# L1 distances of an attention head: part of the features summed on GpSimd, VectorE's running sum in PSUM

**Profile.** The page is one execution under the profiler, slowest core; times in us unless marked ns, Lnnn a source line. Parts: engine busy times, 40 slices in busy tenths (PEclk is TensorE's granted clock), DMA queues, the critical chain, the costliest instruction groups (busy, mean ns, idle before and its releaser), DMA issues. The chain is left out here.

```text
span 16082.6 us, 319050 instructions
## 1 busy us (share of the span) xinstructions
PE 15104.0 (94%) x114688; PEld 13640.3 (85%) x114688; DVE 13141.6 (82%) x17114; ACT 12666.7 (79%) x14868; POOL 521.2 (3%) x740
## 2 busy tenths in 40 slices
PE   8998789999999999999999999999999978999499
PEld 6876489999999999999999999999888867666366
DVE  3444689999999999999999999999888889555444
ACT  3323389999999999999999999999777778788222
POOL 0000300000000000000000000000000000000200
PEclk9999799999999999999999999999999999899699
DMA  2001422212202212213212221222100044000300
GB/s 92 15 32 43 135 77 90 73 60 93 98 33 95 95 33 97 93 35 103 88 45 93 85 79 61 82 82 64 35 23 24 24 165 186 22 23 6 107 28 27
DMA packets 738591, 1102.76 MB, mean 69 GB/s; under 512 B 90272, under 2 KB 615776, under 8 KB 729648
## 3 DMA queue, kind: packets, MB, share of 16 engines
q1 hardware_dynamic: 627120, 693.05, 13.1%
q0 software_dynamic: 111104, 405.00, 7.6%
HBM read 709.48 MB, written 388.43 MB: 68 GB/s over the span
## 5 line engine op out<-in xcount | busy, mean ns | idle before, releaser
L1439 ACT ACTIVATE distances_diff<-distances_q,distances_ks 128x1024 f32<-128x1024 f32 x8704 | 9100.4, 1142 | 229.3 <-PE distances_d_ps L1400 149.0
L1400 PE MATMUL distances_d_ps<-ident,distances_diff 128*128 128x128 f32 x69632 | 8007.1, 274 | 80.4 <-issue 45.9
L1400 PEld LDWEIGHTS distances_d_ps<-ident,distances_diff 128*128 128x128 f32 x69632 | 7671.8, 142 | 251.8 <-ACT distances_diff L1439 170.9
L1492 DVE SCALAR_TENSOR_TENSOR distances_acc<-distances_q,distances_ks,distances_acc 128x1024 f32<-128x1024 f32 x6144 | 7475.2, 1279 | 2.5 <-DMA distances_q<-rows 2.5
L1400 PE MATMUL distances_d_ps<-ident,distances_larger 128*128 128x128 f32 x8192 | 1076.2, 275 | 93.8 <-DVE distances_larger L1483 93.5
L853 DVE TENSOR_TENSOR l_t<-l_t_ps,l_t 128x512 fp32r<-128x512 f32 x1024 | 690.3, 687 | 501.6 <-ACT l_t L906 498.2
L1400 PEld LDWEIGHTS distances_d_ps<-ident,distances_larger 128*128 128x128 f32 x8192 | 936.4, 142 | 101.6 <-DVE distances_larger L1483 101.5
L386 PE MATMUL attend_o_ps<-attend_v,attend_t 128*128 128x256 f32 x4096 | 957.4, 379 | 0.0
L1483 DVE TENSOR_SCALAR distances_larger<-distances_q,distances_ks 128x1024 f32<-128x1024 f32 x1024 | 773.7, 756 | 210.2 <-DMA distances_q<-rows 210.2
L906 ACT CAST products_t<-products_t_ps 128x512 fp32r<-128x512 f32 x1024 | 595.4, 582 | 441.9 <-PE products_t_ps L759 369.6
L853 DVE TENSOR_TENSOR products_t<-products_t_ps,products_t 128x512 fp32r<-128x512 f32 x1024 | 699.1, 688 | 281.5 <-ACT products_t L906 273.7
(11 more groups left out here) (181 smaller groups left out, 13929.2 us busy)
## 6 DMA issues: line engine op xcount, KB each, us to landing
distances_q<-rows POOLq DMA_DIRECT2D x64, 4096.0 KB, 26.2
dist<-distances_d SPq DMA_DIRECT2D x256, 1024.0 KB, 4.6
distances_d<-dist SPq DMA_DIRECT2D x128, 1024.0 KB, 5.3
l_s<-dist SPq DMA_DIRECT2D x32, 4096.0 KB, 12.2
parts<-project_sT POOLq DMA_DIRECT2D x64, 576.0 KB, 4.4
distances_ks<-ks SPq DMA_DIRECT2D x256, 132.0 KB, 2.2
v<-project_v POOLq DMA_DIRECT2D x64, 256.0 KB, 2.8
products_k<-parts SPq DMA_DIRECT2D x32, 512.0 KB, 4.3
```

The costliest lines, as they stand in the source:

```text
L1400: mm = pe.matmul(d_ps[:, par, j, t * P:(t + 1) * P], src[:, t * P:(t + 1) * P], ident[:, :], is_transpose=True, start=start and t * P % BA ...
L1439: act.activation(diff[:, (par * n_abs + n) % TURN, :], q_sb[:, e, :], ACT.Abs, bias=ks_sb[:, par, j, minus_k:minus_k + 1], scale=0.5).then ...
L1492: dve.scalar_tensor_tensor(sums, q, k2, sums, ALU.max, ALU.add).then_inc(acc_done, 1)
```

**Starting point.**

- median of three runs: 16082.64 us
- span of the profiled execution: 16082.6 us
- TensorE busy: 15104.0 us (94%)
- VectorE busy: 13141.6 us (82%)
- ScalarE busy: 12666.7 us (79%)
- GpSimd busy: 521.2 us (3%)

**Task.**

```python
def _l1(q, k, v):
    d = jnp.sum(jnp.abs(q[:, :, None, :] - k[:, None, :, :]), axis=-1)
    return jnp.einsum('bnm,bme->bne', jax.nn.softmax(-d, axis=-1), v)
```

**Modification.** GpSimd sums the first five (even key tiles) or four (odd ones) of the 32 features into p_acc: a maximum with k for each, and an add for each but the first. ScalarE takes 15 or 16 features. VectorE takes twelve: six "front" steps and six "back" steps; the first front step reads p_acc and writes to m_ps in PSUM, the others read and write m_ps, and the last back step writes to acc in SBUF. The back steps of one key tile alternate with the front steps of the next. The plain maxima and their transposes are gone. One key tile is worked at a time, each with its own half of d_ps and of m_ps; keys, p_acc and results have four buffers. A feature that changes sides between even and odd tiles is computed on ScalarE as Relu(q - 2k) in place of Abs, for which project1 writes two more columns of keys. Query rows are loaded by ScalarE's queue in six parts, and GpSimd's by its own. Semaphores are freed from stage to stage.

The pieces below are in the order of the functions of GpSimd, TensorE and VectorE.

```diff
-KS = 2 * E + 4
+KS = 2 * E + 5
+MINUS_2K = 2 * E + 3
...
-ON_SCALAR, ON_MAX = 17, 2
...
+POOL_E = [range(0, 5), range(0, 4)]
+SCALAR_E = [range(5, 20), range(4, 20)]
+FRONT_E, BACK_E = range(20, 26), range(26, 32)
+SHARED_E = FIRST_ROW = 4
+ROWS = [(4, 8), (8, 12), (12, 16), (16, 20), (20, 26), (26, 32)]
+FRONT_ROWS, BACK_ROWS, BACK_AFTER = 4, 5, 2
...
+        p_acc = a.sb("p_acc", [P, RING, QW])
+        p_max = a.sb("p_max", [P, 3, QW])
-        acc = a.sb("acc", [P, 2, KT, QW])
+        acc = a.sb("acc", [P, 2, QW])
...
-        d_ps = a.ps("d_ps", [P, 2, KT, QW])
+        d_ps = a.ps("d_ps", [P, 2, QW])
+        m_ps = a.ps("m_ps", [P, 2, QW])
...
+            def tile(h, half, j, u):
...
+                def larger(n):
+                    pool.tensor_scalar(p_max[:, n % 3, :], pq_sb[:, n, :], BIG, k2[n], ALU.min, ALU.max
+                                       ).then_inc(max_done, 1)
+                def add(n):
+                    pool.wait_ge(max_done, MAXES * g + maxes_before[u] + n)
+                    pool.wait_ge(sum_done, 1 + SUMS * g + sums_before[u] + n)
+                    pool.tensor_tensor(p_acc[:, u, :], p_acc[:, u, :], p_max[:, n % 3, :], ALU.add
+                                       ).then_inc(sum_done, 1)
...
+                pool.wait_ge(chain, CHAIN0 + CHAIN * h + PERIOD * (RING * j + u) - (RING * PERIOD - 1))
...
+                first.then_inc(sum_done, 1)
+                larger(1)
+                for n in range(2, len(k2)):
+                    larger(n)
+                    add(n - 1)
+                add(len(k2) - 1)
...
+                for n in range(len(abs_of[u])):
+                    if n == LATE:
+                        pe.wait_ge(chain, CHAIN0 + CHAIN * h + n_front + PERIOD * t)
+                        turn(1 - u % 2, acc[:, 1 - u % 2, :], False, True).then_inc(d_ready, 1)
+                    at = abs_before[u] + n
+                    pe.wait_ge(abs_done, ABS * g + at + 1)
+                    turn(u % 2, diff[:, at % TURN, :], n == 0, False).then_inc(turned, 1)
...
+            def step(at, row, e, src, dst, before):
+                i, half, j, u = at
+                dve.wait_ge(chain, CHAIN0 + CHAIN * (2 * i + half) + before)
+                k2 = ks_sb[:, u, half * HALF_E + e:half * HALF_E + e + 1]
+                dve.scalar_tensor_tensor(dst, row, k2, src, ALU.max, ALU.add).then_inc(chain, 1)
+            def front(at, n, before):
...
+                    dve.wait_ge(sum_done, 1 + SUMS * g + sums_before[u + 1])
+                step(at, q_sb[:, e - FIRST_ROW, :], e, m_ps[:, u % 2, :] if n else p_acc[:, u, :], m_ps[:, u % 2, :],
+                     before)
+            def back(at, n, before):
...
+                step(at, q_sb[:, e - FIRST_ROW, :], e, m_ps[:, u % 2, :], (acc if last else m_ps)[:, u % 2, :], before)
...
+            def period(i, half, j, u, before, then):
+                done = n_front + PERIOD * (RING * j + u)
+                for n in range(n_front):
+                    front((i, half, *then), n, done + 2 * n - 1 if n else 0 if before else done)
...
+                    back((i, half, j, u), n, done + 2 * n)
+                take(before or (i, half, *((j, u - 1) if u else (j - 1, RING - 1))))
```

More of the change, by code:

```diff
@@ L67 @@
 HALF_E = E // 2
-ON_SCALAR, ON_MAX = 17, 2
[L69 to L72, removed]
+POOL_E = [range(0, 5), range(0, 4)]
[4 more added lines that the diff above has]
+FRONT_ROWS, BACK_ROWS, BACK_AFTER = 4, 5, 2
 class Place:
     def __init__(self, nc, ctx, stage):
-        self.nc, self.ctx, self.stage = nc, ctx, stage
+        self.nc, self.ctx, self.stage, self.sems = nc, ctx, stage, []
     def sb(self, name, shape, dtype=F32):
@@ L85, in ps, with block @@
         return self.ctx.enter_context(self.nc.psum_tensor(f"{self.stage}_{name}", shape, F32))
+    spent = []
     def sem(self, name):
-        return self.ctx.enter_context(self.nc.semaphore(f"{self.stage}_{name}"))
+        self.sems.append(self.nc.alloc_semaphore(name=f"{self.stage}_{name}"))
+        return self.sems[-1]
+    def block(self):
+        if Place.spent:
+            self.nc.clear_and_free_semaphores(Place.spent)
+        Place.spent = self.sems
+        return self.ctx.enter_context(self.nc.Block())
     def pair(self, name):
@@ L1283, in distances @@
     QT = QW // P
-    KT = 2
-    STEPS = N // (KT * P)
     HELD = TOKENS // QW
+    RING = 4
+    LOOP = TILES // RING
     TURN = 4
-    n_abs = len(SCALAR_E) * KT
-    n_max = len(MAX_E) * KT
-    n_acc = len(SUM_E) * KT
+    LATE = 6
+    BIG = 3.4028234e38
+    n_front, n_back = len(FRONT_E), len(BACK_E)
+    PERIOD = n_front + n_back
+    CHAIN = TILES * PERIOD
+    CHAIN0 = 4 * PERIOD
+    assert n_front == n_back
+    abs_of = [SCALAR_E[u % 2] for u in range(RING)]
+    max_of = [POOL_E[u % 2] for u in range(RING)]
@@ L1291, in distances @@
+    abs_before = [sum(len(x) for x in abs_of[:u]) for u in range(RING + 1)]
+    sums_before = [sum(len(x) for x in max_of[:u]) for u in range(RING + 1)]
+    ABS, SUMS = abs_before[RING], sums_before[RING]
     with ExitStack() as ctx:
         a = Place(nc, ctx, "distances")
-        q_sb = a.sb("q", [P, HALF_E, QW])
-        ks_sb = a.sb("ks", [P, 2, KT, KS])
-        acc = a.sb("acc", [P, 2, KT, QW])
-        diff = a.sb("diff", [P, TURN, QW])
-        larger = a.sb("larger", [P, TURN, QW])
@@ L1298, in distances @@
-        d_sb = a.sb("d", [P, 2, QT, KT * P])
-        d_ps = a.ps("d_ps", [P, 2, KT, QW])
-        q_in = [a.sem(f"q_in{i}") for i in range(4)]
-        ks_in = a.pair("ks_in")
-        acc_done = a.sem("acc_done")
+        pq_sb = a.sb("pq", [P, len(POOL_E[0]), QW])
+        q_sb = a.sb("q", [P, HALF_E - FIRST_ROW, QW])
+        ks_sb = a.sb("ks", [P, RING, KS])
+        p_acc = a.sb("p_acc", [P, RING, QW])
+        p_max = a.sb("p_max", [P, 3, QW])
+        gate = a.sb("gate", [P, 1])
+        acc = a.sb("acc", [P, 2, QW])
@@ L1303, in distances @@
+        diff = a.sb("diff", [P, TURN, QW])
+        d_sb = a.sb("d", [P, RING, QT, P])
+        d_ps = a.ps("d_ps", [P, 2, QW])
+        m_ps = a.ps("m_ps", [P, 2, QW])
+        pq_in = a.sem("pq_in")
+        row_in = [a.sem(f"row_in{n}") for n in range(len(ROWS))]
+        ks_in = [a.sem(f"ks_in{u}") for u in range(RING)]
+        preset = a.sem("preset")
+        max_done = a.sem("max_done")
+        sum_done = a.sem("sum_done")
+        chain = a.sem("chain")
         abs_done = a.sem("abs_done")
-        max_done = a.sem("max_done")
@@ L1305, in distances @@
         turned = a.sem("turned")
-        max_turned = a.sem("max_turned")
         d_ready = a.sem("d_ready")
         d_copied = a.sem("d_copied")
[L1309 to L1325, removed]
+        stored = [a.sem(f"stored{u}") for u in range(RING)]
@@ new lines, in distances, with rows_of, part_of, halves @@
+        back_in = [a.sem(f"back_in{u}") for u in range(RING)]
+        block = a.block()
+        def rows_of(half, first, end, i):
+            return rows2[half * HALF_E + first:half * HALF_E + end, bass.ds(i * QW, QW)].partition_broadcast(P)
+        def part_of(e):
+            return next(n for n, (first, end) in enumerate(ROWS) if first <= e < end)
+        def halves(eng, half_pass):
+            with eng.Fori(0, HELD - 1) as i:
+                half_pass(i, 0, (i, 1))
+                half_pass(i, 1, (i + 1, 0))
+            half_pass(HELD - 1, 0, (HELD - 1, 1))
+            half_pass(HELD - 1, 1, None)
@@ L1342, in turn_over @@
[L1342 to L1359, removed]
@@ L1374, in _, with load_ks, place @@
-            sp.wait_ge(stored[0], 16 * (HELD * STEPS + 1))
-            sp.wait_ge(stored[1], 16 * (HELD * STEPS + 2))
+            for u in range(RING):
+                sp.sem_inc(stored[u], 16)
+                sp.sem_inc(back_in[u], 16)
+            def load_ks(batch, j, u):
+                sp.dma_start(ks_sb[:, u:u + 1, :], ks_tiles[:, bass.ds(batch * TILES + RING * j + u, 1), :]
+                             ).then_inc(ks_in[u], 16)
+            def place(i, j, u):
+                return out_tiles[:, bass.ds(i * QT, QT), bass.ds((RING * j + u) * P, P)]
@@ new lines, in leave @@
+            def leave(i, half, j, u, next_ks, back):
+                h = 2 * i + half
+                sp.wait_ge(d_copied, 2 + TILES * h + RING * j + u + 1)
+                sp.dma_start(place(i, j, u), d_sb[:, u, :, :]).then_inc(stored[u], 16)
+                b = (u - 1) % RING
+                if back is not None:
+                    sp.wait_ge(stored[b], 16 * (LOOP * h + (j if u else j - 1) + 2))
+                if next_ks:
+                    load_ks(*next_ks, u)
+                if back is not None:
+                    sp.dma_start(d_sb[:, b, :, :], place(i, back, b)).then_inc(back_in[b], 16)
@@ new lines, in half_tiles @@
+            def half_tiles(i, half, batch, next_batch):
+                with sp.Fori(0, LOOP - 1) as j:
+                    for u in range(RING):
```

(189 more changed lines are left out.)

83 lines of the change are left out of this document (21 added, 62 removed).

**Effect.** The edit cost 2.0% of the run time.

The changed kernel takes 16399.42 us (median, 16396.85 to 16402.24) against 16081.09 us before: a ratio of 1.0202, 95% interval 1.0187 to 1.0216. It is 2% slower, where I forecast 5% faster.

The account below looks back on a forecast made before the run. ScalarE was taken to set the pace at 16.2 us a tile, VectorE (15.8) and TensorE (15.2) close behind; its 803 us gain gave 15280 us, plus 20 us for new half-pass ends: 15300 us, between 15120 and 15650.

Parts of the forecast that it names:

- ScalarE gives up 1.5 features a tile: Distance stage: ScalarE, setting the pace, drops to 15.5 x 1.046 = 16.2 us a tile, gaining about 803 us.
- A sum kept in PSUM costs VectorE what one in SBUF does: VectorE's sums: assumed 1.217 us each in PSUM too, so 12 sums and a 1.18 us copy take 15.8 us a tile.
- GpSimd's budget of 2.03 us an instruction: GpSimd's 4.5 maxima and 3.5 adds a tile: may average 16.2 / 8 = 2.03 us before GpSimd sets the pace.
- The price of GpSimd's instructions: GpSimd's arithmetic, estimated from the skill: 3.5 adds take 7.9 us a tile, leaving 1.8 us per maximum, just fitting.
- The way to a slower end: GpSimd's instructions average 2.6 us, alone or held up by VectorE: 20.8 us a tile, kernel 17400 us; chance of slower 0.10.

**Why the prediction was wrong.**

The main cause of the slower kernel is a loop that runs through one engine's latency. GpSimd sums a part of each key tile's features, and VectorE's first step on the tile needs that sum. GpSimd gets a tile's keys only after the result of the tile four before has been copied, and its store issued; then it computes its whole sum; then VectorE may begin. With five features, in the first half of a tile's features, that is 3.7 + 17.8 + 0.2 = 21.7 us from the copy to VectorE's step, and VectorE has 15.5 us of other work in that time, so it stands idle for the rest. With nothing changed but the moment of the key reload, 6 to 11 us ahead of the copy's end instead of 0.8 us behind it, the kernel took 15670.41 us instead of 16399.42.

- **ScalarE gives up 1.5 features a tile, 803 us in all.** The price holds: its instructions keep their length (1139 ns, 1142 ns before), and 8130.4 us for 7680 of them make 1.06 us each, against 1.05 us before; the new Relu form took 1137 ns. But the time did not go away: ScalarE's idle time ahead of these instructions rose from 229 to 1320 us.
- **A sum kept in PSUM costs VectorE what one in SBUF does.** Right: 1.203 us spacing, 1.217 us before. In a tile without a wait VectorE needed 15.5 us, forecast 15.8.
- **GpSimd's budget of 2.03 us an instruction, 16.2 us a tile.** This is the step that failed. I treated GpSimd as a fourth engine beside three others, with a throughput to be met, and put the wait for its input at nothing. On average it meets that throughput: by the timeline a tile of the first half makes (18.1 + 15.3) / 2 = 16.7 us, one of the second (15.4 + 12.7) / 2 = 14.1 us, 15.4 us over both against 16.2. In the first half it misses it by 0.5 us, an estimated 130 us over 256 tiles, which is not what made the kernel slower: with the keys early and GpSimd's work as it was, the kernel took 15670.41 us. A throughput does not tell enough where an engine is handed its input late and its output is needed soon. With four key buffers GpSimd looks as if it could run four tiles ahead; the reload behind the result's store left it one tile's work of VectorE, 15.5 us, for a sum of 13 to 18 us plus 3.7 us.
- **The price of GpSimd's instructions.** The adds took 2378 ns. The Trainium skill (GPSIMD Engine Reference, section 3.1) gives 4497 ns for an add of twice the elements, half of which, 2.25 us, was my estimate; the trace agrees to within 6%. A plain maximum took 1119 ns, less than the 1.8 us allowed. What I had counted as one more maximum, the first instruction of a tile in the first half, took 4.15 us; it is a maximum and a subtraction with two per-partition values. In its plain form, which leaves the key sums out, it took 1.28 us and the kernel 16096.52 us, 303 us less.
- **The way to a slower end.** I named a slow GpSimd, at 2.6 us an instruction and 17400 us. It was GpSimd, but not its average, which was 15.4 / 8 = 1.9 us. With the slow instruction replaced and the keys still late, GpSimd had less work and waited more for keys (1184 us between 4000 and 11500 us, 901 before that edit), and VectorE still waited 889 us for it.
- **How much of the forecast was there.** With the early key reload and the plain first instruction together, the key sums left out, the kernel took 15481.06 us, a ratio of 0.9637 (0.9621 to 0.9653) to the kernel before and inside my range, though 181 us above the forecast of 15300. In that kernel VectorE waits 19 us for query rows at each end of a half pass (32 key tiles over 32 features), and its one step that reads two inputs in SBUF takes 1993 ns instead of about 1280, 0.7 us on each tile, which makes 15.5 + 0.7 = 16.2 us of work for VectorE where 15.8 had been forecast; no run separates the two. A kernel that keeps the key sums would have to subtract them elsewhere, which no run prices; with them, and only the keys early, it is 15670.41 us, 20 us above my range. The two edits gave 729 and 303 us alone and 918 us together, less than their sum, as two edits that shorten the same loop would.

**What to carry to other kernels.**

When work is moved to an idle engine, do not only compare its busy time per tile with the others': write down the loop from the event that frees its input buffer, through its whole latency, to the instruction that needs its output, and compare that with what the waiting engine has to do meanwhile. A buffer should be reloaded when its last reader is done, not in the same breath as a later store; one wait moved was worth 4% of this kernel. Look for the idle time ahead of the first instruction of a tile, on each engine, and follow it from releaser to releaser until it closes.

**What the runs showed of the hardware.**

In these runs VectorE and GpSimd get in each other's way in one kind of VectorE's instructions only. In the kernel with the early key reload and the plain first instruction GpSimd runs ahead of VectorE, and this instruction meets GpSimd's sums. This is its timeline at one such step:

```profile
7028.50 2.36 POOL L1432 TENSOR_TENSOR distances_p_acc<-distances_p_acc,distances_p_max 128x1024 f32<-128x1024 f32 x1
7028.72 3.23 DVE L1570 SCALAR_TENSOR_TENSOR distances_m_ps<-distances_q,distances_ks,distances_p_acc 128x1024 f32<-128x1024 f32 x1
...
7030.85 2.09 POOL L1426 TENSOR_SCALAR distances_p_max<-distances_pq,distances_ks 128x1024 f32<-128x1024 f32 x1
7031.86 12.00 DVE L1570 SCALAR_TENSOR_TENSOR distances_m_ps<-distances_q,distances_ks,distances_m_ps 128x1024 f32<-128x1024 f32 x10
```

VectorE's step from p_acc, both of whose large inputs lie in SBUF, takes 3.23 us here: it starts 0.22 us into an add of GpSimd and lasts about 2 us longer than alone; GpSimd's maximum that begins before its end takes 2.09 us instead of 1.12. The ten steps behind it, with one input in PSUM, take 1.2 us each while GpSimd works on, and beside such steps none of the 1792 plain maxima of the changed kernel took over 1165 ns. The two do not slow each other down, they wait for each other: the step ends 1.09 us after the add has ended (7028.50 + 2.36 = 7030.86 against 7028.72 + 3.23 = 7031.95). Of the 512 such steps of this kernel 446 start during an add of GpSimd, at any point of it, and 435 of these end 1.08 to 1.10 us after the add's end. GpSimd's adds keep their length (a median of 2382 ns where they meet such a step, 2381 ns elsewhere), and the maxima that meet one have a median of 2088 ns against 1116. That the overlap is the cause is read from the timelines; no run here moved p_acc out of SBUF. The Trainium skill (GPSIMD Engine Reference, section 1) says that GpSimd shares its SBUF interfaces with VectorE, with contention where a VectorE instruction has two SBUF inputs; the trace agrees, at 1993 ns on average for that step and 1277 ns for the others.

TensorE's granted clock fell after its waits. In the changed kernel TensorE did nothing for 6.5 us up to 7034.48, and the table by stretch shows what it was granted (columns: the stretch and its length, busy time and count of each engine, granted clock, DMA share, GB/s):

```profile
7019.00:7028.00 9.00, 9.00 (x83) 8.77 (x81) 9.00 (x8) 9.00 (x10) 9.00 (x5) 1.00 0.00 0
7028.00:7034.40 6.40, 0.01 (x1) 0.00 (x0) 6.37 (x7) 2.83 (x3) 6.09 (x4) 0.89 0.00 0
7034.40:7040.00 5.60, 5.52 (x27) 5.52 (x28) 5.60 (x5) 2.40 (x3) 1.58 (x2) 0.52 0.37 107
7040.00:7046.00 6.00, 6.00 (x58) 6.00 (x56) 6.00 (x6) 5.86 (x6) 6.00 (x4) 1.00 0.00 1
```

After the idle time the clock was 0.52, the lower of the two levels (1.2 GHz), for nearly all of 5.6 us, with 27 transposes at 0.2 us instead of 0.11; ScalarE, whose four buffers TensorE empties, got through three instructions in that stretch instead of five. This is a consequence of the loop, not its cause: VectorE's two kinds of copy waited only 29 and 30 us for TensorE between 4000 and 11500 us, and VectorE went on working through this stretch. But here TensorE's idle time cost ScalarE more than its own length.
